# Constant multiplies on TensorE around the slot-table multiplies of a mixture-of-experts kernel

## The chip, the core and the metric

The kernel runs on one core of a Trainium2 chip. The metric is the device time of one execution in microseconds (us); lower is better. TensorE runs at one of two clock levels, 1.2 and 2.4 GHz; the profile gives the granted clock of a stretch as a share, 0.50 or 1.00.

## What is computed

A small recurrent cell runs over 32 time steps, its trace goes through an attention layer, and the result through eight experts of which each of the 1024 tokens takes two. The part that matters here is the last:

```python
logits = ht @ gate_w                       # 1024 tokens x 8 experts
top_vals, top_idx = jax.lax.top_k(logits, 2)
gates = softmax(top_vals)
for e in range(8):
    we = sum(gates * (top_idx == e))
    ye = silu(ht @ w1[e]) * (ht @ w3[e]) @ w2[e]
    out = out + we[:, None] * ye
```

## The kernel before, in words

Five instruction streams are written out by hand, one for each engine and one for the DMA queue of SyncE, and they meet at semaphores. Each engine runs its stream strictly in the order written. The program goes through three stages: the recurrent cell (TensorE line L1143 and L1165, to 159 us), attention (L1231 with 128x256 tiles, L1308 and others, to 368 us), and the experts (from 396.8 us). Between attention and experts lies the routing, with which this text deals.

In the routing, VectorE works through a chain of some forty short operations, each of which waits for the one before it. It first makes a mask of the chosen experts. TensorE multiplies the mask with a triangle and with ones into bank 2 (L1372, L1373), which gives running counts. VectorE turns the counts into a slot for each of 2048 token choices (L1008 to L1041), and then builds two sets of maps: `tile_maps` (L1041 to L1049) and, in two halves, `at_place` (L1052, twice; each half increments `placed`). TensorE waits for each half and multiplies the maps in sixteen steps into bank 3 (L1378): the first eight steps need the first half, the last eight the second. While that goes on, VectorE works out which expert each tile of 128 slots belongs to (L1057 to L1064). Then it waits for the sixteen multiplies, copies bank 3 (L1066) and casts the token numbers (L1067, `token_i`).

GpSimd waits for `token_i` and issues indirect DMAs that gather 128 rows of the normed tokens for a tile (L517). TensorE waits for the first gather and transposes the rows (L1389, `turn_rows`), ScalarE and VectorE split them into a high and a low part (L729, L1097), and TensorE then multiplies the first tile with its expert's weights: `up_half(0, 0)` and `up_half(0, 1)`, 24 multiplies of 448 columns (L1231, through the helper `products`). After them come the transposes of tile 1 (L1389 again), and then a loop over tile pairs with up multiplies (L1231), transposes of the hidden values (L1417) and down multiplies (L1428), the latter into bank 7, columns 0 to 255.

ScalarE meanwhile waits for the tile tables and writes the high parts of the second tile's weights (L704, four operations), ahead of its part of the first tile's rows (L729) in its own stream.

Bank 7 is used once in attention's first step (L1220, 163 us) and then not before the first down multiply of the loop. `ones` is a 128x128 block of the constant table, and the table's first 256 columns are the identity and the triangle; all are 32-bit floats.

Of the kernel before, what the change touches and what calls it, by code (L numbers as in the profile page):

```python
# [34 lines left out]
PAIR = 2 * P  # L35
# [5 lines left out]
QKV = (QK_HEADS + KVH) * HD  # L41
SLOT_TILES = (TOK * TOPK + E * (P - 1)) // P
TURNS = 3
EXPERT = 2 * DC * FF + FC * D
RAW = DC * QKV
ROOM = 14464
# [78 lines left out]
def constants():  # L125
# [24 lines left out]
    c[:, C_TOKEN:C_TOKEN + GROUPS] = np.arange(P)[:, None] + np.arange(GROUPS)[None, :] * P  # L150
    turn = np.arange(E + 1) % TURNS
    c[:, C_STEP:C_STEP + E] = turn[1:] - turn[:-1]
# [3 lines left out]
def build(nc, drive_in, x_tok, cond, coupling_t, coefs, bias, ln_w, ff_ln_w, wqkv, wo, gate_w, w1, w3, w2, table, out):  # L156
    ctx = ExitStack()
    with ctx:
        def sb(name, shape, dt=F32):
            return ctx.enter_context(nc.sbuf_tensor(name, shape, dt))  # L160
# [32 lines left out]
        const = sb("const", [P, C_END])  # L193
# [14 lines left out]
        def raw_piece(turn, q):  # L208

            h, m = divmod(q, 2)  # L210
            off = m * DC * FF
            at = turn * EXPERT + off
            v = work[:, at:at + DC * FF] if isinstance(turn, int) else work[:, ds(at, DC * FF)]
# [50 lines left out]
        ones = const[:, C_ONES:C_ONES + P]  # L264
# [23 lines left out]

        at = Room(work, TURNS * EXPERT)
        big = at.take(GROUPS * E * E)  # L290
# [39 lines left out]
        bank = [ctx.enter_context(nc.psum_tensor(f"bank{i}", [P, 512], F32)) for i in range(8)]  # L330
# [88 lines left out]
        def _(sp):  # L419
# [5 lines left out]
            for signal, lo, hi in ((in_first, 0, FIRST), (in_attn, FIRST, T)):  # L425
                if lo > 0:
                    sp.wait_ge(rk_mm, 4)
                for (dst, _, n), src in zip(PIECES, (wqkv, wo)):
                    sp.dma_start(dst[:, lo * n:hi * n], src.rearrange("p a n -> p (a n)")[:, lo * n:hi * n]).then_inc(signal, 16)
                if lo == 0:  # L430
                    sp.dma_start(drive[:, FIRST + 1:T, :], drive_in[:, FIRST + 1:T, :]).then_inc(in_drive, 16)
# [6 lines left out]
            def load(e):  # L438
                for m, (src, off, a, n) in enumerate(MATRICES):
                    if e > 0:  # L440
                        sp.wait_ge(in_expert[m], e * 16)
                    at = e % TURNS * EXPERT + off
                    sp.dma_start(work[:, at:at + a * n].rearrange("p (a n) -> p a n", a=a), src[e]).then_inc(in_expert[m], 16)
# [25 lines left out]
            sp.wait_ge(tiles_ok, 3)  # L469
            for e in range(TURNS, E):  # L470

                n = sp.value_load(ends_i[0:1, e - TURNS:e - TURNS + 1], min_val=1, max_val=SLOT_TILES)
                sp.wait_ge(y_mm, n + 1)
# [71 lines left out]
        def _(act):  # L545
# [195 lines left out]
            def raw_ready(s):  # L741
                e = act.value_load(tile_i[0:1, 0, ds(s, 1)], min_val=0, max_val=E - 1)
                turn = act.value_load(tile_i[0:1, 1, ds(s, 1)], min_val=0, max_val=TURNS - 1)
                for m in range(2):
# [382 lines left out]
        def _(pe):  # L1127
            mm = nc.tensor.matmul
# [89 lines left out]
            for u in range(PAIRS):  # L1218
                pe.wait_ge(spread_ok, u + 1)
                mm(bank[NORM_BANK[u]][:, 0:PAIR], const[0:B, C_ONES:C_ONES + P], spread[:, u * PAIR:(u + 1) * PAIR],  # L1220
                   start=True, stop=True).then_inc(ssq_ok, 1)
# [149 lines left out]
            n = GROUPS * E  # L1371
            mm(bank[2][:, 0:n], tri, flat, start=True, stop=True)  # L1372
            mm(bank[2][:, n:2 * n], ones, flat, start=True, stop=True).then_inc(cum_mm, 1)  # L1373


            for i in range(TOPK * GROUPS):
                pe.wait_ge(placed, TOPK + 2 + i // GROUPS + 1)
                last = mm(bank[3][:, 0:4 * (SLOT_TILES + 1)], at_place[:, i, :], tile_maps[:, :, i, :],  # L1378
                          start=(i == 0), stop=(i == TOPK * GROUPS - 1))
            last.then_inc(ids_mm, 1)  # L1380


            pe.wait_ge(tiles_ok, 3)
# [14 lines left out]
            def weights(turn, off, n):  # L1398
                return work[:, ds(turn * EXPERT + off, n)]

# [99 lines left out]
```

## Time and profile before

| | us |
|---|---|
| median of 3 runs | 617.97 |
| lowest, highest | 617.11, 619.77 |
| the profiled execution, whole time | 618.44 |
| its span, first to last instruction | 616.3 |
| TensorE busy in the span | 528.4 (86%) |
| VectorE / ScalarE / GpSimd busy | 405.3 / 316.5 / 126.5 |
| mean granted TensorE clock | 0.923 |

The profile was taken of one execution. In it a time like 386.94 counts from the first instruction. A row of the timeline gives a start, a duration, the engine, the source line and how many instructions were merged into it (x16); in brackets, how long the engine had been idle before it and what ended that. A multiply of 32-bit floats shows as two records on TensorE, one of the kernel's reduced-precision type (fp32r) as one. Busy times of TensorE count a record from its start to its modelled end, so back-to-back records overlap.

### The profile page before, as it was taken

The page shows a single profiled execution, that of the slowest core. Times are in us where ns is not written, and L with a number is a line of the kernel's source. Part 1 is how long each engine was busy: PE and PEld are TensorE (multiplying, and loading weights), DVE is VectorE, ACT ScalarE, POOL GpSimd, SP SyncE. Part 2 cuts the span into 40 slices and gives each one's busy share as a digit, 9 for nine tenths or more (in the row PEclk, how much of TensorE's full clock was granted, in tenths as well). Part 3 has the DMA queues.
Part 4 walks back from the last instruction along what each step waited for, and adds up shares of the span by engine and source line. Part 5 has one row for each costly group of instructions (what it writes and reads, how often), then busy time and mean ns, then how long its engine had stood idle before and what let it go on. Part 6 is the DMA issues. An engine that isn't in the chain of part 4 may idle for free.

```text
span 616.3 us, 31884 instructions
## 1 busy us (share of the span) xinstructions
PE 528.4 (86%) x13027; PEld 484.7 (79%) x13028; DVE 405.3 (66%) x971; ACT 316.5 (51%) x838; POOL 126.5 (21%) x97
## 2 busy tenths in 40 slices
PE   4999999999696698997986692599999999999992
PEld 4888888888586587987976692489999999999991
DVE  3666666666497846847747527568777877777770
ACT  4555555555563544545544412256666666666550
POOL 0000000000053430431420000203332332233222
PEclk9999999999797887997999765599999999999997
DMA  5700000000500000000007017005555931222113
GB/s 157 312 0 0 0 0 0 0 0 0 180 0 3 1 1 4 1 1 2 0 1 247 1 63 262 26 10 172 166 150 171 342 73 26 34 34 26 26 26 85
DMA packets 21483, 40.06 MB, mean 65 GB/s; under 512 B 1984, under 2 KB 15680, under 8 KB 21184
## 3 DMA queue, kind: packets, MB, share of 16 engines
q1 hardware_dynamic: 16992, 33.53, 15.5%
q0 software_dynamic: 4464, 6.16, 6.0%
q8 instruction: 18, 0.29, 0.2%
q14 instruction: 9, 0.07, 0.0%
HBM read 34.44 MB, written 6.29 MB: 66 GB/s over the span
## 4 chain that ended last, share of the span: by engine, by line
PE 73%; DVE 10%; issue 9%; ACT 4%; POOL 2%; DVEq 1%; POOLq 0%; ACTq 0%
PE bank L1231 23%; PE bank L1143 14%; PE bank L1428 11%; PE bank L1308 8%; PE bank L1165 6%; PE bank L1417 3%; DVE split_inputs L916 2%; DVE work L882 1%; POOL work L500 1%; DVE work L877 1%; PE bank L1293 1%; ACT split_inputs L646 1%; PE bank L1343 1%; PE bank L1304 1%; PE bank L1389 1%
## 5 line engine op out<-in xcount | busy, mean ns | idle before, releaser
L1231 PE MATMUL bank<-split_weights,split_inputs 128*128 128x448 f32 (+1 forms) x600 | 139.4, 382 | 2.5 <-DVE split_inputs L1097 2.1
L1231 PEld LDWEIGHTS bank<-split_weights,split_inputs 128*128 128x128 f32 x600 | 112.3, 191 | 13.9 <-ACT work L626 1.8
L966 DVE TENSOR_TENSOR split_weights<-work,split_weights 128x896 fp32r<-128x896 f32 x96 | 102.5, 1090 | 30.1 <-ACT split_weights L704 30.0
L1143 PE MATMUL bank<-work 128*32 128x64 f32 x5384 | 111.4, 224 | 10.2 <-ACT work L562 7.6
L500 POOL TENSOR_TENSOR work<-work 128x512 f32<-128x512 f32 x40 | 53.2, 1334 | 253.3 <-DVE work L882 253.3
L704 ACT ACTIVATE split_weights<-work 128x896 fp32r (+1 forms) x96 | 87.9, 945 | 31.4 <-issue 30.4
L1143 PEld LDWEIGHTS bank<-work 128*32 128x32 f32 x5384 | 86.8, 110 | 15.7 <-issue 7.8
L1428 PE MATMUL bank<-work 128*128 x322 | 73.4, 379 | 0.5 <-ACT work L739 0.5
L1231 PE MATMUL bank<-split_inputs,split_weights 128*128 128x256 f32 x480 | 69.3, 310 | 4.7 <-DVE split_inputs L872 3.8
L1231 PEld LDWEIGHTS bank<-split_inputs,split_weights 128*128 128x128 f32 x480 | 67.0, 218 | 6.0 <-issue 4.7
L574 ACT ACTIVATE work<-bank 128x64 f32<-128x64 f32 x256 | 43.3, 221 | 53.5 <-PE bank L1143 53.5
L540 POOL DMA_INDIRECT sum<-work,target_i x23 | 43.2, 1879 | 130.0 <-DVE work L1090 130.0
L626 ACT ACTIVATE work<-bank 64x512 f32<-64x512 f32 x80 | 47.4, 592 | 42.0 <-DVE work L877 40.7
L1428 PEld LDWEIGHTS bank<-work 128*128 128x128 f32 x322 | 59.3, 190 | 7.9 <-issue 0.8
L1165 PE MATMUL bank<-work 128*32 128x32 f32 x4096 | 59.8, 199 | 5.4 <-ACT work L574 5.4
L1165 PEld LDWEIGHTS bank<-work 128*32 128x32 f32 x4096 | 46.8, 112 | 12.1 <-ACT work L574 10.2
L1308 PE MATMUL bank<-split_weights,split_inputs 128*128 128x256 f32 x384 | 50.3, 293 | 0.0
L1308 PEld LDWEIGHTS bank<-split_weights,split_inputs 128*128 128x128 f32 x384 | 48.9, 201 | 0.0
L882 DVE TENSOR_TENSOR work<-work,const 128x512 f32<-128x512 f32 x40 | 41.0, 1030 | 9.3 <-ACT work L626 9.3
L517 POOL DMA_INDIRECT work<-normed_rows,token_i x24 | 27.0, 1125 | 74.6 <-DVE target_i L1071 58.9
L916 DVE TENSOR_TENSOR split_inputs<-bank,split_inputs 128x512 fp32r<-128x512 f32 x32 | 19.8, 681 | 24.5 <-ACT split_inputs L646 24.5
L807 DVE SCALAR_TENSOR_TENSOR work<-work,bank 128x64 f32<-128x64 f32 x96 | 21.2, 221 | 22.0 <-ACT work L574 17.4
(143 smaller groups left out, 583.0 us busy)
## 6 DMA issues: line engine op xcount, KB each, us to landing
work<-w SPq DMA_DIRECT2D x24, 896.0 KB, 6.7
work<-wqkv SPq DMA_DIRECT2D x1, 2688.0 KB, 10.8
work<-wo SPq DMA_DIRECT2D x1, 1792.0 KB, 14.7
normed_rows<-trace SPq DMA_DIRECT2D x1, 1024.0 KB, 10.6
drive<-drive_in SPq DMA_DIRECT2D x1, 864.0 KB, 6.0
work<-x_tok SPq DMA_DIRECT2D x1, 768.0 KB, 4.7
sum<-drive SPq DMA_DIRECT2D x1, 768.0 KB, 3.8
work<-wqkv SPq DMA_DIRECT2D x1, 384.0 KB, 4.2
```

The lines of the kernel that those rows point to most:

```text
L500: tt(rotated(hp), by_head(rope_a[:, hp % ROPE_BUFFERS, :]), by_head(swapped[:, hp % ROPE_BUFFERS, :]), ALU.add).then_inc(rot_ok, 1)
L540: nc.gpsimd.indirect_dma_start(out=sum_dram, out_offset=bass.IndirectOffsetOnAxis(ap=target_i[:, s:s + 1], axis=0), in_=y_sb[:, s % 2, :], ...
L574: nc.scalar.activation(out, src, func, **kw).then_inc(rk_act, 1)
L626: nc.scalar.activation(swapped[64 * half:64 * half + 64, hp % ROPE_BUFFERS, :], src, ACT.Copy).then_inc(swap_ok, 1)
L704: nc.scalar.activation(up_piece(par, q, 0), raw_piece(turn, q), ACT.Copy).then_inc(up_high, 1)
L882: tt(by_t(half), by_t(half), sin_b, ALU.mult).then_inc(b_ok, 1)
L966: tt(up_piece(par, q, 1), raw_piece(turn, q), as_f32(up_piece(par, q, 0)), ALU.subtract).then_inc(up_low, 1)
L1143: last = mm(bank[to][own, 0:W], scale_of[scale][:, own], x, start=start, stop=stop, skip_group_check=True)
L1165: mm(bank[SUM_BANK[k]][j * B:(j + 1) * B, to * B:(to + 1) * B], coupling_sb[:, c, at_col:at_col + B], tanh_sb[:, c * B:(c + 1) * B], start ...
L1231: last = mm(out, stat_of(a), move_of(b), start=(at == 0), stop=(at == n - 1))
L1308: last = mm(bank[3][:, 0:D], o_hl[:, a, h, :], wo_hl[:, b, h, :], start=False, stop=(h == H - 1 and a == 1), skip_group_check=True)
L1428: last = mm(bank[7][:, 0:D], hidden_t[:, f, :], weights(turn, 2 * DC * FF + f * D, D), start=(f == 0), stop=(f == FC - 1))
```

## The change

A helper `keep_busy(n)` issues `n` multiplies of the constant `ones` with 256 columns of the constant table into bank 7, with no wait and no signal. It is called with 18 after the counting multiplies, ahead of the wait for the first half of `at_place`, and with 10 behind the sixteen map multiplies, ahead of the wait for the first gathered rows. Nothing reads what they write. No other engine's stream changes.

```diff
+BUSY = (18, 10)
...
             mm(bank[2][:, n:2 * n], ones, flat, start=True, stop=True).then_inc(cum_mm, 1)
 
+            def keep_busy(n):
+                for _ in range(n):
+                    mm(bank[7][:, 0:PAIR], ones, const[:, 0:PAIR], start=True, stop=True)
+
+            keep_busy(BUSY[0])
             for i in range(TOPK * GROUPS):
                 pe.wait_ge(placed, TOPK + 2 + i // GROUPS + 1)
                 last = mm(bank[3][:, 0:4 * (SLOT_TILES + 1)], at_place[:, i, :], tile_maps[:, :, i, :],
                           start=(i == 0), stop=(i == TOPK * GROUPS - 1))
             last.then_inc(ids_mm, 1)
+            keep_busy(BUSY[1])
 
             pe.wait_ge(tiles_ok, 3)
```

On TensorE the stretch from the last gate logits to the first expert's multiplies stands in a row like this before (line, operation, output and inputs, size, count; `mask` and `split_weights` hold the routing's mask and maps there):

```order
L1343 MATMUL bank<-gate_sb,work 128x8 x4
L1372 MATMUL bank<-mask,const 128x64
L1373 MATMUL bank<-mask,const 128x64
L1378 MATMUL bank<-split_weights 128x96 x16
L1389 MATMUL bank<-const,work 128x128 x2
L1231 MATMUL bank<-split_weights,split_inputs 128x448 x24
```

and like this after it, where the file's lines are one to seven higher:

```order
L1344 MATMUL bank<-gate_sb,work 128x8 x4
L1373 MATMUL bank<-mask,const 128x64
L1374 MATMUL bank<-mask,const 128x64
L1379 MATMUL bank<-const 128x256 x18
L1384 MATMUL bank<-split_weights 128x96 x16
L1379 MATMUL bank<-const 128x256 x10
L1396 MATMUL bank<-const,work 128x128 x2
L1232 MATMUL bank<-split_weights,split_inputs 128x448 x24
```

The two new rows stand on either side of the sixteen map multiplies; everything else keeps its place.

## Rows read from the trace of the kernel before

**Rows 1.** The page's second part: granted TensorE clock in 40 equal slices, in tenths

```profile
PEclk9999999999797887997999765599999999999997
```

**Rows 2.** Busy time by stretch: stretch, length, PE, PEld, DVE, ACT, POOL, PEclk, DMA

```profile
376.70:387.00 10.30, 0.07 (x2) 0.06 (x1) 9.49 (x26) 0.00 (x0) 0.00 (x0) 0.50 0.49 164
391.00:395.10 4.10, 0.00 (x0) 0.00 (x0) 2.79 (x7) 3.47 (x4) 2.45 (x2) 0.50 0.10 32
396.80:401.50 4.70, 4.70 (x13) 4.17 (x14) 0.95 (x1) 0.54 (x1) 0.83 (x1) 0.50 0.12 31
401.60:403.90 2.30, 2.30 (x13) 2.09 (x12) 1.62 (x2) 0.55 (x1) 0.00 (x0) 1.00 0.00 0
411.00:606.00 195.00, 193.56 (x1026) 175.43 (x1024) 147.03 (x196) 118.24 (x171) 64.19 (x42) 1.00 0.37 99
```

**Rows 3.** Timeline of TensorE from the counts to tile 1: start, us, instruction [idle before]

```profile
376.08 0.64 PE L1373 MATMUL bank<-mask,const 128*128 128x64 f32 x2
386.94 3.65 PE L1378 MATMUL bank<-split_weights 128*128 128x96 f32 x16 [10.23 <-DVE split_weights L1052]
395.19 0.66 PE L1389 MATMUL bank<-const,work 128*128 128x128 f32 x2 [4.60 <-issue]
396.78 7.33 PE L1231 MATMUL bank<-split_weights,split_inputs 128*128 128x448 f32 x24 [0.93 <-DVE split_inputs L1097]
403.95 0.38 PE L1389 MATMUL bank<-const,work 128*128 128x128 f32 x2
```

**Rows 4.** Timeline of VectorE over the map multiplies

```profile
385.67 2.35 DVE L1052 TENSOR_TENSOR split_weights<-place,const 128x1024 fp32r<-128x1024 f32 x2
...
389.56 0.16 DVE L1064 CAST ends_i<-cnt 128x8 uint32<-128x8 f32 x1
390.63 0.26 DVE L1066 COPY slot_maps<-bank 128x96 f32<-128x96 f32 x1 [0.90 <-PE bank L1378]
390.92 0.18 DVE L1067 CAST token_i<-slot_maps 128x24 uint32<-128x24 f32 x1
```

**Rows 5.** Gather to split: GpSimd's L517 in 390 to 400 us (first, last start), timelines

```profile
L517 POOLq MOVE  x3: 29/29/29, 391.2 to 395.9; - x3
...
391.30 3.47 ACT L704 ACTIVATE split_weights<-work 128x896 fp32r x4 [15.08 <-issue]
...
392.07 1.27 POOL L517 DMA_INDIRECT work<-normed_rows,token_i  x1 [58.94 <-DVE target_i L1071]
...
395.89 0.38 ACT L729 ACTIVATE split_inputs<-bank 128x256 fp32r<-128x256 f32 x1 [1.12 <-PE bank L1389]
...
396.30 0.42 DVE L1097 TENSOR_TENSOR split_inputs<-bank,split_inputs 128x256 fp32r<-128x256 f32 x1 [1.38 <-ACT split_inputs L729]
```

**Rows 6.** Steps at either clock: timelines, and L1428 at 411.3 (min/median/max ns, first to last start)

```profile
162.65 0.63 PE L1220 MATMUL bank<-work,const 32*128 32x256 f32 x1
...
163.07 0.63 PE L1220 MATMUL bank<-work,const 32*128 32x256 f32 x1
...
L1428 PE MATMUL bank<-work x14: 379/379/381, 411.4 to 414.2; 128*128 x14
...
407.99 0.93 PE L1417 MATMUL bank<-const,work 128*128 128x128 f32 x7
408.67 2.68 PE L1231 MATMUL bank<-split_weights,split_inputs 128*128 128x448 f32 x12
...
411.18 0.38 PE L1389 MATMUL bank<-const,work 128*128 128x128 f32 x2
```

**Rows 7.** Stretches of TensorE alone: stretch, length, PE busy, PEclk, DMA share, GB/s

```profile
341.10:346.90 5.80, 5.80 (x50) 0.50 0.01 3
351.80:353.70 1.90, 0.00 (x0) 1.00 0.00 0
354.40:360.80 6.40, 6.40 (x32) 0.50 0.43 147
404.40:405.40 1.00, 0.00 (x0) 1.00 0.00 0
```

## The prediction

> **What bounds the kernel now.** I read the page's slices first: the granted clock is full nearly everywhere, with a hole between attention and experts [rows 1]. Then busy time by stretch [rows 2]. From 411 to 606 us TensorE is busy 193.56 of 195 us at full clock: the experts' loop is bound by TensorE, so whatever reaches the loop earlier ends the kernel earlier by as much. Ahead of it TensorE does nothing for 10.2 us while VectorE is busy 9.49 of 10.3 us, nothing again while the gather runs, and then multiplies 4.7 us without a pause at half clock before the clock rises. So two things set the moment at which the loop starts: a chain VectorE - map multiplies - VectorE - gather - transposes, and the clock of what TensorE does in it. The timelines give the chain link by link [rows 3 to 5]: the map multiplies run 386.94 to 390.59, VectorE has waited 0.90 us for them, `token_i` is done at 391.10, GpSimd moves at 391.2 and issues the gather at 392.07, the transposes begin at 395.19, the 24 multiplies at 396.78, tile 1's transposes at 403.95.
>
> **The prices of a step** [rows 6]. A 32-bit multiply is two records, and the records of 256 columns follow each other by 0.215 us at full clock (L1428: 14 from 411.4 to 414.2, 2.8/13) and by 0.42 at half (L1220, 162.65 to 163.07). The new ones have the same columns and type, so I take these prices. One new multiply is then 0.43 us at full and 0.85 at half clock. The 128-column step of L1417 comes every 0.11 us at full clock, (0.93 - 0.27)/6, a pair of transposes takes 0.38, and twelve up multiplies take 2.51 (408.67 to 411.18).
>
> The Trainium skill ("TensorE: Matmul & The Clock Gate", Back-to-back issue gap) gives a spacing of N/1.2 ns at the low clock, N/2.4 + 2.5 at the high. An estimate by that for 256 columns is 213 and 109 ns for one multiply, a quarter of the rows' price; by it the first burst would be over after 18 x 0.213 = 3.8 us, at 380.6, and the sum would be that of the fourth rival below. The rows decide: four times that, as two records of twice that.
>
> **The first burst, 18 multiplies (36 records).** It starts behind the counts, at 376.72 [rows 3]. The clock is at half there [rows 2]. When does it rise? After the stop at 391 to 395 it rose about 4.75 us after dense work began (396.78 to some 401.5) [rows 2]; elsewhere it was still at half after 5.8 us of busy TensorE, of which the first part was short steps [rows 7]. I take 4.75, with 0 and 6 as ends. Then 4.75/0.42 = 11 records at half and 25 x 0.215 = 5.4 us at full: the burst ends at 386.9. With 0 it ends at 384.5, with 6 at 387.4 (14 at half, 22 x 0.215). The first map step can start at 386.94, so the burst is hidden behind VectorE's chain, 0.5 us late at worst. That costs nothing either: the second half of the maps comes only at 388.02 (385.67 + 2.35) [rows 4], and VectorE looks at the result only at 389.72 (below), so all sixteen steps at full clock, 1.9 us, may begin as late as 387.8. If the cover were gone, each us past 387.8 would cost a us.
>
> **The map multiplies at full clock.** Before, 16 steps took 3.65 us at half clock. L1378 at full clock isn't in the trace; L1417's steps with weights of the same width take 0.11 us there, and half of its own spacing at half clock is the same, (3.65 - 0.41)/15/2 = 0.11, where 0.41 is the length of one record; even at 0.16 a step, midway to its price at half clock, the sum below would not change. The second eight start at 388.05 and end at 388.05 + 8 x 0.11 + 0.16 = 389.1. VectorE is with other work until 389.72 [rows 4], so its wait of 0.90 us goes and L1066 starts at 389.75: **0.87 us gained**, and no more, since VectorE's own tables are late next. `token_i` is done at 390.23. From there GpSimd and the DMA are as before, 4.09 us from `token_i` to the first transpose (391.10 to 395.19): rows at 394.32. GpSimd's first move at 391.2, right behind `token_i`, says that it waits for nothing else.
>
> **The second burst, 10 multiplies.** It stands behind the maps and ahead of the wait for the gather: 388.93 + 20 x 0.215 = 393.2. The gather covers it by 1.1 us. At half clock it would take 8.4 us and end at 397, 2.7 behind the rows. Behind it on TensorE wait the transposes, and for those everything.
>
> **Transposes and split.** At full clock the pair takes 0.38 instead of 0.66 us: 394.70. ScalarE's four weight copies run to 391.30 + 3.47 = 394.77 whatever TensorE does [rows 5], so L729 starts at 394.80 instead of 395.89. That is 1.09 us, 0.87 + 0.28 less 0.06 for ScalarE. The split takes the same as before, and the 24 multiplies start at 395.69.
>
> **The 24 multiplies at full clock.** They took 7.17 us (396.78 to 403.95); at full clock 2 x 2.51 = 5.02. **2.15 us gained**, if the clock holds over the gap from 393.4 to 395.7, in which TensorE has two pauses of 0.9 and 1.0 us with the transposes between. A pause over 404.4 to 405.4 kept the clock; one that lasted at least from 351.8 to 353.7 kept it for that long, but by 354.4 it was lost [rows 7]. I take it that it holds. Had the clock risen in the kernel before after 3 or 6 us instead of 4.75, the gain here would be 1.35 or 2.7, since 2.15 us lost in 4.75 us at half clock are 0.45 for each; those are the ends, as the moment of the rise may differ from run to run.
>
> **Sum.** 0.87 + 0.28 - 0.06 + 2.15 = 3.24 us, with 1.09 + 1.35 = 2.4 and 1.09 + 2.7 = 3.8 as ends. Tile 1's transposes start at 400.7, and from there each step waits for one of this chain (weights, tables and the first three experts are in place), so all of it reaches the end. Against the profiled execution's 618.44 that is 615.2. That execution lies 0.47 above the median of the runs; against the median it is 614.7. I say 615.0. 0.5% is about what a measurement of this kernel can tell from no change, 3.09 us here, so the forecast lies on that border.
>
> **Rivals.**
> - *The clock falls in the gap before the 24 multiplies.* Then they start 1.09 us early and take 7.17 as before: 618.44 - 1.09 = 617.3; if it falls or returns midway, some 616.5. For it: the two pauses sum to 1.9 us, as much as the pause after which the clock was lost [rows 7]. Against: the transposes lie between them.
> - *The head start isn't passed on*, because the gather lands when it did before: 615.2 + 0.87 = 616.1. For it: SyncE's or other transfers might set the landing. Against: the DMA share in that stretch is 0.10 [rows 2].
> - *Slower: the constants don't raise the clock.* TensorE was busy for all of 354.4 to 360.8 at half clock [rows 7], and through the maps as well. Then the first burst takes 36 x 0.42 = 15.1 us, to 391.9; the maps end at 395.5, 4.9 late, the second burst runs from 395.3 to 403.7, the transposes start 8.5 us late, and the time is 627. It decides from a burst that ends after 388.7 (390.59 less 1.9), which by the same working is a rise later than 8.7 us after the start. Against: those busy stretches were short steps, while the new ones are of the shape of L1428's, with which the loop runs at full clock throughout [rows 2].
> - *The bursts are too short to do anything*: at one record a multiply the first takes at most 18 x 0.42 = 7.6 us and ends by 384.3, TensorE stops again for 2.6 us or more ahead of the maps, the clock falls as after 351.8, the second burst ends by 394.8, and the chain is as before: 618.4. Against: L1220 shows two records for each source multiply.
>
> **How the numbers follow.** Forecast 0.60, of which 0.36 beyond 0.5% faster and 0.24 within; clock lost in the gap 0.20; head start lost 0.10; slower 0.06; no effect 0.04. Faster: 0.36 and a little of the second rival, 0.37. Slower: 0.06. The rest, 0.57, is within 0.5%. The range goes from 613.7 (the median less 3.8, and 0.5 for its own uncertainty) to 617.4 (the first rival at its full price); it leaves out the last two rivals and tails, under 0.2.
>
> **What would show it.** Right: the clock at full before 384 us and until the loop; the new multiplies as 56 records, ended by 387.8 and 393.5; the map steps 0.11 us apart with no wait of L1066 on them; L1066 at 389.75, the transposes near 394.3, the 24 multiplies in 5.0 us. Wrong: L1378 starting after 388, L1389 waiting for nothing but the burst, or a half-clock stretch behind 394.

## The result and the profile after

| | before | after |
|---|---|---|
| median, us (22 runs each) | 618.48 | 615.48 |
| lowest to highest, us | 616.42 up | 612.16 to 617.91 |
| ratio of the times (95% interval) | | 0.9949 (0.9934 to 0.9964) |
| the profiled execution, us | 618.44 | 616.44 |
| its span, us | 616.3 | 614.4 |
| mean granted clock | 0.923 | 0.945 |

The kernel is 0.5% faster, about 3 us; the forecast was 615.0, and the gain lies on the border of 0.5% on which the forecast had put it. One run of before, of 1694.89 us, is left out of the ratio. Without it the median of before is 617.97, 2.5 us above the median of after; the means lie 3.2 us apart.

The profiled executions differ by only 2.0 us, and that has to be understood first. The counting multiplies began at 375.60 in the trace of before and at 377.04 in the trace of after, although nothing ahead of them changed. So the readings below are taken from the start of the counting multiplies (L1373 after, L1372 before). TensorE's timeline of after answers to [rows 3] (start, us, instruction, idle before):

```profile
377.04 0.69 PE L1373 MATMUL bank<-mask,const 128*128 128x64 f32 x2 [1.95 <-DVE mask L999]
377.94 10.22 PE L1379 MATMUL bank<-const 128*128 128x256 f32 x36
388.39 2.23 PE L1384 MATMUL bank<-split_weights 128*128 128x96 f32 x16 [0.23 <-DVE split_weights L1053]
390.46 4.55 PE L1379 MATMUL bank<-const 128*128 128x256 f32 x20
395.63 0.41 PE L1396 MATMUL bank<-const,work 128*128 128x128 f32 x2 [0.63 <-issue]
397.01 5.13 PE L1232 MATMUL bank<-split_weights,split_inputs 128*128 128x448 f32 x24 [0.96 <-DVE split_inputs L1098]
401.97 0.38 PE L1396 MATMUL bank<-const,work 128*128 128x128 f32 x2
```

Both bursts are there, as 36 and 20 records. The pause ahead of the maps has shrunk from 10.23 to 0.23 us, that ahead of the transposes from 4.60 to 0.63; the maps take 2.23 instead of 3.65 us, the 24 multiplies 4.96 to the next transposes instead of 7.17. VectorE, GpSimd and ScalarE behind the maps, answering to [rows 4] and [rows 5]:

```profile
391.01 0.17 DVE L1065 CAST ends_i<-cnt 128x8 uint32<-128x8 f32 x1
391.08 0.25 DVE L1067 COPY slot_maps<-bank 128x96 f32<-128x96 f32 x1
391.37 0.18 DVE L1068 CAST token_i<-slot_maps 128x24 uint32<-128x24 f32 x1
...
392.52 1.26 POOL L518 DMA_INDIRECT work<-normed_rows,token_i  x1 [57.89 <-DVE target_i L1072]
392.75 3.47 ACT L705 ACTIVATE split_weights<-work 128x896 fp32r x4 [15.09 <-issue]
...
396.13 0.36 ACT L730 ACTIVATE split_inputs<-bank 128x256 fp32r<-128x256 f32 x1
```

The copy of the maps has no idle time ahead of it: VectorE's wait of 0.90 us is gone and the copy follows its own tables. The clock, by stretches of TensorE's work (stretch, length, PE busy, PEclk, DMA share, GB/s), answering to [rows 2]:

```profile
377.90:382.40 4.50, 4.50 (x13) 0.50 1.03 334
382.50:388.10 5.60, 5.60 (x27) 1.00 0.11 37
388.40:390.60 2.20, 2.16 (x17) 1.00 0.00 0
395.05:395.60 0.55, 0.00 (x0) 1.00 0.01 0
396.05:397.00 0.95, 0.00 (x0) 1.00 0.45 121
397.00:401.90 4.90, 4.89 (x24) 1.00 0.10 30
409.00:604.00 195.00, 193.57 (x1026) 1.00 0.38 99
```

The first burst begins at half clock and the clock rises under it, about 4.5 us in. From there it stays full through the maps, both pauses and the 24 multiplies. The bursts don't lengthen VectorE's chain ahead of the maps: `at_place` begins 10.08 us after the start of the counting multiplies (387.12 less 377.04), and 10.07 in the kernel before. The loop is as full as before (193.57 of 195 us against 193.56), so nothing is given back in it. Link by link, from the start of the counting multiplies:

| | before | after | difference | forecast |
|---|---|---|---|---|
| VectorE's copy of the maps | 15.03 | 14.04 | 0.99 | 0.87 |
| first transposes | 19.59 | 18.59 | 1.00 | 0.87 |
| the 24 multiplies | 21.18 | 19.97 | 1.21 | 1.09 |
| tile 1's transposes | 28.35 | 24.93 | 3.42 | 3.24 |

The last line, from the counts to tile 1's transposes, is called the interval below. From its end to the span's end both traces take 212.4 us, so what the interval gains, the kernel gains.

### The profile page after: what moved, and what is told of

It is laid out like the page before. It is cut to its first block, busy times and chain, and to the rows that moved or that the text cites. A ratio compares the mean times of both kernels' runs of the same rounds, so it can differ in the third digit from the quotient of the medians.

```text
span 614.4 us, 31996 instructions
## 1 busy us (share of the span) xinstructions
PE 537.0 (87%) x13083; PEld 491.7 (80%) x13084; DVE 406.3 (66%) x971; ACT 317.0 (52%) x838; POOL 127.9 (21%) x97
## 4 chain that ended last, share of the span: by engine, by line
PE 69%; DVE 11%; issue 10%; ACT 5%; POOL 2%; DVEq 1%; POOLq 0%; ACTq 0%
PE bank L1232 21%; PE bank L1144 14%; PE bank L1435 11%; PE bank L1166 6%; PE bank L1309 6%; PE bank L1424 3%; DVE split_inputs L917 2%; DVE work L883 2%; POOL work L501 2%; DVE work L878 2%; PE bank L1294 1%; PE bank L1271 1%; PE bank L1344 1%; ACT split_inputs L647 1%; ACT work L627 1%
## 5 line engine op out<-in xcount | busy, mean ns | idle before, releaser
L1232 PE MATMUL bank<-split_weights,split_inputs 128*128 128x448 f32 (+1 forms) x600 | 137.0, 377 | 2.6 <-DVE split_inputs L1098 2.1
L1232 PEld LDWEIGHTS bank<-split_weights,split_inputs 128*128 128x128 f32 x600 | 110.5, 188 | 13.2 <-ACT work L627 1.4
L1232 PE MATMUL bank<-split_inputs,split_weights 128*128 128x256 f32 x480 | 66.9, 303 | 4.3 <-DVE split_inputs L873 3.4
L1232 PEld LDWEIGHTS bank<-split_inputs,split_weights 128*128 128x128 f32 x480 | 64.7, 211 | 5.3 <-issue 4.1
L1309 PEld LDWEIGHTS bank<-split_weights,split_inputs 128*128 128x128 f32 x384 | 48.8, 200 | 0.0
L883 DVE TENSOR_TENSOR work<-work,const 128x512 f32<-128x512 f32 x40 | 42.2, 1058 | 9.9 <-ACT work L627 9.9
L878 DVE TENSOR_TENSOR work<-bank,const 128x512 f32<-128x512 f32 x40 | 26.9, 683 | 14.2 <-PE bank L1232 13.9
```

The lines of the kernel that those rows point to most:

```text
L883: tt(by_t(half), by_t(half), sin_b, ALU.mult).then_inc(b_ok, 1)
L1232: last = mm(out, stat_of(a), move_of(b), start=(at == 0), stop=(at == n - 1))
L1309: last = mm(bank[3][:, 0:D], o_hl[:, a, h, :], wo_hl[:, b, h, :], start=False, stop=(h == H - 1 and a == 1), skip_group_check=True)
```

## Experiments

A few tenths of a per cent are hard to tell by times that spread over 4 us and more; the interval in each trace tells them, and the times stand beside it. Ratios are to the kernel before. Each kernel's edit is against the changed kernel, but for the last two, where each is against the kernel ahead of it.

**Only the first burst, and only the second.**

```diff
-BUSY = (18, 10)
+BUSY = (18, 0)
```

> Only the first burst (18 multiplies), none behind the maps. Measured on one interval of the trace, from the start of the counting multiplies to the start of tile 1's transposes: 28.35 us in the kernel before, 24.93 with both bursts. My theory (two separate gains: 1.0 us from the map multiplies at full clock, 2.4 from transposes and the 24 multiplies at full clock): the first stays, the clock is lost while TensorE waits over 4 us for the gather, so the interval is about 27.3 and the 24 multiplies take about 7 us; whole time about 617.4 against 618.5 of before. Rival (the first burst alone brings it, the clock holds through the gather): interval about 25.0, 24 multiplies in 5.0 us.

TensorE's timeline, and stretches with the clock in the third column from the right:

```profile
374.71 0.69 PE L1373 MATMUL bank<-mask,const 128*128 128x64 f32 x2 [1.95 <-DVE mask L999]
...
393.32 0.66 PE L1396 MATMUL bank<-const,work 128*128 128x128 f32 x2 [5.02 <-issue]
394.92 6.42 PE L1232 MATMUL bank<-split_weights,split_inputs 128*128 128x448 f32 x24 [0.93 <-DVE split_inputs L1098]
401.17 0.38 PE L1396 MATMUL bank<-const,work 128*128 128x128 f32 x2
...
388.30:390.90 2.60, 0.00 (x1) 1.00 0.00 0
391.00:393.30 2.30, 0.00 (x0) 0.50 0.19 57
...
394.90:397.70 2.80, 2.78 (x8) 0.50 0.15 47
397.80:401.10 3.30, 3.30 (x18) 1.00 0.00 0
```

The transposes begin 18.61 us after the counts, as with both bursts (18.59): the earlier gather belongs to the first burst alone. Then the clock is lost in the pause of 5.02 us; the transposes take 0.66 us again and the 24 multiplies 6.25. The interval is 26.46: nearer to my 27.3 than to the rival's 25.0, with the clock back after 2.8 us of the 24 multiplies and not after 4.75. The time was 617.46 against 618.67 us, ratio 0.9986 (0.9962 to 1.0009).

```diff
-BUSY = (18, 10)
+BUSY = (0, 10)
```

> Only the second burst (10 multiplies), none ahead of the maps. My theory: the maps run at half clock as before (16 steps in 3.65 us), the burst starts at half clock behind them, some 11 of its 20 records cost 0.42 us and the rest 0.215, so it ends 6.5 us later, about 1.9 us after the rows have landed; the transposes wait for it, but run with the 24 multiplies at full clock: interval 28.35 + 1.9 - 0.3 - 2.15 = 27.8 (26.8 to 29.5 by the moment at which the clock rises), time about 618. Rival (the burst is hidden behind the gather whatever the clock): transposes no later than before, interval about 25.9, time about 616.1.

```profile
377.01 0.69 PE L1373 MATMUL bank<-mask,const 128*128 128x64 f32 x2 [1.95 <-DVE mask L999]
...
388.35 3.65 PE L1384 MATMUL bank<-split_weights 128*128 128x96 f32 x16 [10.23 <-DVE split_weights L1053]
391.80 6.85 PE L1379 MATMUL bank<-const 128*128 128x256 f32 x20
398.49 0.38 PE L1396 MATMUL bank<-const,work 128*128 128x128 f32 x2
399.80 5.22 PE L1232 MATMUL bank<-split_weights,split_inputs 128*128 128x448 f32 x24 [0.93 <-DVE split_inputs L1098]
404.86 0.38 PE L1396 MATMUL bank<-const,work 128*128 128x128 f32 x2
```

The same ten multiplies that took 4.55 us now take 6.85, because they start at half clock: it is granted 0.50 from 391.80 to 396.40, and 1.00 behind that. The transposes have no idle time ahead of them: they wait for the burst, and come 21.48 us after the counts, 1.89 later than in the kernel before. The 24 multiplies run at full clock (5.06) and pay that back: interval 27.85, expected 27.8, the rival's was 25.9. The time was 616.65 us, ratio 0.9989 (0.9965 to 1.0014). So neither burst does it alone: one trace each shows 1.9 and 0.5 us of the interval against 3.4 together. The second burst is hidden behind the gather only at the clock to which the first has brought TensorE.

**How much cover the first burst has.**

```diff
-BUSY = (18, 10)
+BUSY = (20, 10)
```

> First burst of 20 multiplies instead of 18, second of 10. My theory (the cover ahead of the second eight map multiplies and VectorE's tables, 0.9 us past the arrival of the first maps, is real): the maps start up to 0.7 us later, VectorE's copy no later than right behind its own tables, and the interval from the counts to tile 1's transposes stays 24.9. Rival (each us of burst past the first maps costs a us): 25.6.

The maps start 11.63 us after the counts (375.95 to 387.58), 0.28 later than with 18. The interval is 24.94 (to 400.89), and VectorE's copy comes 14.05 us after the counts, with 18 multiplies 14.04: the delay costs nothing, as the second half of the maps and VectorE's own tables come later anyway. Its one time, 615.05 us, is like the changed kernel's.

```diff
-BUSY = (18, 10)
+BUSY = (26, 10)
```

> First burst of 26 multiplies instead of 18, second of 10. My theory: 8 more multiplies at full clock are 3.45 us; the burst ended 0.23 us before the first maps were there, so the maps start 3.2 us later, all sixteen in one row, 2.0 us; VectorE's copy starts 2.6 us later than with 18 and all behind it as well: interval 24.93 + 2.6 = 27.5, time about 618.1 where 18 give 615.5. Rival (the second burst's cover behind the maps takes it up, or VectorE's tables do): interval at most 26.

```profile
377.46 0.69 PE L1373 MATMUL bank<-mask,const 128*128 128x64 f32 x2 [1.95 <-DVE mask L999]
...
378.37 13.74 PE L1379 MATMUL bank<-const 128*128 128x256 f32 x52
391.75 2.07 PE L1384 MATMUL bank<-split_weights 128*128 128x96 f32 x16
...
404.90 0.38 PE L1396 MATMUL bank<-const,work 128*128 128x128 f32 x2
...
393.86 0.26 DVE L1067 COPY slot_maps<-bank 128x96 f32<-128x96 f32 x1 [2.26 <-PE bank L1384]
```

Here the burst is too long, and it shows as a wait of 2.26 us that VectorE's copy has for the maps. The copy comes 16.40 us after the counts instead of 14.04, and the interval is 27.44, expected 27.5. This is the last step of the slower rival, from a burst that is too long to the time: the copy comes 2.36 us later, and the interval grows by 2.51. The time was 617.71, ratio 0.9973 (0.995 to 0.9995).

**Whether the gap ahead of the 24 multiplies can lose the clock.**

```diff
-BUSY = (18, 10)
+BUSY = (18, 5)
```

> Both bursts, the second of 5 instead of 10. My theory: the burst ends 2.2 us earlier, so TensorE stops for about 2.8 us ahead of the rows and 1.0 behind the transposes; the kernel before lost the clock over such a stop, so it is lost here too, at the transposes or shortly after the 24 multiplies have begun: 24 multiplies in 6.5 to 7.2 us instead of 4.96, interval 26.5 to 27.4, time about 617. Rival (any burst behind the maps keeps the clock): 24 multiplies in 5.0 us, interval 24.9, time as with 10.

```profile
372.50 0.69 PE L1373 MATMUL bank<-mask,const 128*128 128x64 f32 x2 [1.95 <-DVE mask L999]
...
391.08 0.42 PE L1396 MATMUL bank<-const,work 128*128 128x128 f32 x2 [2.76 <-issue]
...
398.79 0.38 PE L1396 MATMUL bank<-const,work 128*128 128x128 f32 x2
...
388.30:391.00 2.70, 0.02 (x1) 1.00 0.17 49
391.05:391.90 0.85, 0.42 (x2) 1.00 0.00 0
392.05:395.40 3.35, 2.93 (x8) 0.50 0.23 72
395.45:398.70 3.25, 3.25 (x18) 1.00 0.00 0
```

With half the burst TensorE pauses 2.76 us, does the transposes still at full clock, and has lost it when the 24 multiplies start. The interval is 26.29, a little under the 26.5 to 27.4 of my theory; the rival's was 24.9. So the second burst is needed for its length and not only as work behind the maps: the rival of the clock lost in the gap is a real mechanism, which ten multiplies keep away. The time was 615.8, ratio 0.9968 (0.9945 to 0.9991); that can't be told from the changed kernel's, while the interval can.

**The changed kernel itself, twice more,** beside the kernels of the next paragraphs.

> The changed kernel itself, beside the two with more bursts. Both theories: interval from the counts to tile 1's transposes 24.9 to 25.2 where the clock holds over the gap ahead of the 24 multiplies, and up to 26.5 where it falls there; time about 615.5, 0.995 of before.

> The changed kernel once more, beside the one with bursts everywhere. Both theories: interval 24.9, time 0.994 to 0.995 of before; a fall of the clock in the gap ahead of the 24 multiplies, if this execution shows one, would give 26 to 27.

Intervals 24.94 (375.69 to 400.63) and 25.04 (375.74 to 400.78), times 615.01 and 615.1 us, ratios 0.994 (0.9921 to 0.996) and 0.9949 (0.9929 to 0.9969). The clock held over the gap in all three traces of the changed kernel.

**The same in more waits.** If a filled wait keeps the clock, other half-clock stretches should go the same way. The first kernel adds bursts at the end of attention; what TensorE writes there goes to banks that no one is reading.

```diff
-BUSY = (18, 10)
+BUSY = (22, 10)
+TAIL = (3, 6, 5, 4, 3)
...
+            def keep_busy(n, b=7):
+                for _ in range(n):
+                    mm(bank[b][:, 0:PAIR], ones, const[:, 0:PAIR], start=True, stop=True)
...
             turn_probs(u, 0)
+            keep_busy(TAIL[0], 2)
             mix_values(u, 0, projected=False)
             turn_probs(u, 1)
+            keep_busy(TAIL[1], 2)
             mix_values(u, 1)
             project_out(u, 0)
+            keep_busy(TAIL[2], 1)
             gate_logits(0)
             project_out(u, 1)
+            keep_busy(TAIL[3], 1)
             gate_logits(1)
+            keep_busy(TAIL[4], 1)
```

> Bursts in five more waits of TensorE, at the end of attention: 3 multiplies ahead of the first mixing of the last pair, 6 ahead of the second, 5 and 4 ahead of the two groups of gate logits, 3 ahead of the counting multiplies (banks 2 and 1); the first burst of the change grows to 22, since it would then start at full clock. In the traces so far that stretch, from the first transposes of the last pair to the counting multiplies, takes 39.8 to 42.3 us, with half clock for 14 to 27 of them. My theory (TensorE is on the path there and the clock holds when the waits are filled): the clock stays full, the half-clock stretches get back 0.45 us each where TensorE is dense and less where others set the pace, some 4 to 6 us off that stretch, 35 to 37 us, and the counts to tile 1 again 25: time about 611. Rival (VectorE and ScalarE set the pace of that stretch): no less than 39.5 us, time as with the change, about 615.5.

From the first transposes of the last pair (334.94) to the counts (369.53) it takes 34.59 us, where the kernel before takes 42.26 and the least of the other traces with that stretch unchanged was 39.8. I had expected 35 to 37, the rival no less than 39.5. The stretch of before, then that of this kernel with two behind it, from the maps and the second burst, and their timeline:

```profile
333.40:375.60 42.20, 30.79 (x225) 0.70 0.32 106
```

```profile
335.00:369.50 34.50, 31.64 (x266) 1.00 0.36 120
380.70:382.60 1.90, 1.84 (x15) 1.00 0.00 0
382.75:386.10 3.35, 3.35 (x10) 0.50 0.00 0
...
380.72 2.33 PE L1390 MATMUL bank<-split_weights 128*128 128x96 f32 x16 [0.98 <-DVE split_weights L1054]
382.85 6.17 PE L1333 MATMUL bank<-const 128*128 128x256 f32 x20
```

The clock is full to the end of attention, and the time is 610.74 us, ratio 0.9851 (0.9803 to 0.9898). But the counts-to-tile-1 interval was 25.68 and not 25: the first burst now starts at full clock, so even 22 multiplies end 0.98 us ahead of the maps, and 2.0 us into the maps the clock falls. The second burst then takes 6.17 us and the transposes wait for it.

The second kernel is the first with three bursts more, in attention's first pair.

```diff
+            keep_busy(7, 3)
             score(0, 0)
+            keep_busy(2, 3)
             score(0, 1)
...
                 project(u + 1, 6, 8)
+                if first:
+                    keep_busy(12)
                 mix_values(u, 0)
```

> As the kernel with bursts at the end of attention, and 7, 2 and 12 more multiplies in the three long waits of attention's first pair (ahead of the first and the second scores and of the first mixing). The traces show two half-clock stretches of 6.8 to 10.2 us there, between 190 and 222 us. My theory: they go, at 0.45 us for each us of dense work in them, 3 to 5 us more off: about 607. Rival: attention's first pair is paced by VectorE, ScalarE and GpSimd, which are busy through those waits, and no time is gained: as the kernel without these three.

The time is 605.25 us, ratio 0.978 (0.9749 to 0.9812), 5.5 less than without them; the profiled executions, 605.75 and 609.94, differ by 4.2. The stretch from the first projections (167.42, 167.04 without) to the output projection's first step (L1306: 224.82, 228.65) is shorter by just these 4.2 us, so the rival, by which other engines set the pace there and nothing is gained, is out. Its clock here and without:

```profile
188.00:222.00 34.00, 31.83 (x472) 1.00 0.01 2
```

```profile
188.00:222.00 34.00, 23.08 (x409) 0.75 0.01 2
```

The third kernel is the second with the pause ahead of the maps closed and with bursts around the norms ahead of attention.

```diff
-BUSY = (22, 10)
+BUSY = (24, 10)
...
+            keep_busy(4, 6)
             for u in range(PAIRS):
                 pe.wait_ge(spread_ok, u + 1)
                 mm(bank[NORM_BANK[u]][:, 0:PAIR], ...)
+            keep_busy(3, 6)
```

> As the kernel with bursts in all the waits, but 24 instead of 22 in the first burst of the change, and 4 and 3 more around the norm multiplies ahead of attention (bank 6). With 22 the burst began at full clock, ended 1.0 us ahead of the maps, and the clock fell 2.0 us into them, so the second burst of 10 ran longer than the gather and the interval from the counts to tile 1's transposes was 25.6 instead of 24.9. My theory (that pause lost the clock): two more multiplies close it, the clock holds, interval 24.8; and the half clock from 160 to 171 us goes, some 2 to 3 us; time about 602. Rival (the sixteen map steps themselves lose the clock where they follow a long burst, pause or not): interval 25.6 again.

```profile
365.29 0.43 PE L1389 MATMUL bank<-mask,const 128*128 128x64 f32 x2 [0.55 <-DVE mask L1000]
...
365.78 10.58 PE L1222 MATMUL bank<-const 128*128 128x256 f32 x48
376.48 2.23 PE L1396 MATMUL bank<-split_weights 128*128 128x96 f32 x16
378.54 4.55 PE L1222 MATMUL bank<-const 128*128 128x256 f32 x20
...
390.05 0.38 PE L1408 MATMUL bank<-const,work 128*128 128x128 f32 x2
```

No pause stands ahead of the maps, the second burst takes 4.55 us again, and the interval is 24.76, expected 24.8 against the rival's 25.6. So the maps don't lose the clock by themselves: it fell in the two traces with the pause of 0.98 us ahead of them and holds in this one without it. Around the norms, from 160 to 171 us, the mean clock is 1.00 instead of 0.53. The time is 601.83 us, ratio 0.9734 (0.9695 to 0.9773) to the kernel before: the fastest of this study, 2.2% under the changed kernel, which took 615.1 beside it.

## Why the prediction was right, and where it wasn't

- **What bounds the kernel.** As forecast: what the interval gained reached the end; the 212.4 us behind it are the same before and after, and lie between 212.0 and 212.8 in all the traces.
- **Prices.** In the trace after, the last 24 records of the first burst, each 0.38 us long, take 5.34 us from 382.82 on and so follow each other by 0.216 us ((5.34 - 0.38)/23). Seven of those ahead of the rise, each 0.63 long, take 3.19 us from 378.48 on, 0.43 apart ((3.19 - 0.63)/6). The forecast was 0.215 and 0.42, with two records for each multiply. So a multiply of 256 columns costs 0.43 us at full clock. The Trainium skill ("FP8 and Floating Point Precision", TensorE Precision Notes) has a true 32-bit multiply make four passes through the array. By the spacing in the Trainium skill ("TensorE: Matmul & The Clock Gate", Back-to-back issue gap) four passes of 256 columns are an estimate of 4 x 109 = 436 ns; the trace agrees, with 2 x 216 = 432.
- **When the clock rises.** 4.5 us into the burst (377.9 to about 382.45), forecast 4.75; in the six other traces whose first burst begins at half clock, 4.5 to 5.1. The burst ended 0.23 us ahead of the maps, in the two further traces of the same kernel 0.03; forecast within 0.1 of them.
- **The map multiplies.** 2.23 us at full clock. The gain of the copy was 0.99 instead of 0.87: this term was sized too low by 0.12. I let the copy begin where VectorE's last table ends, but it begins at 391.08, while that one still runs (391.01 + 0.17).
- **Transposes and split.** 0.21 us as forecast (0.22), with ScalarE's weight copies last, as forecast: they end at 396.22 and L730 begins at 396.13.
- **The 24 multiplies.** 2.21 us, forecast 2.15. This rests on the one trace of before, in which the clock rose 4.75 us into them. With the first burst alone and with five multiplies in the second it rose after 2.8 and 2.95 us; had it done so in the kernel before, the gain here would be about 1.3 us (6.25 less 4.96). No second trace of before settles it; the mean times, 3.2 us apart with 0.9 either way, allow both sums, 2.5 and 3.4.
- **The profiled execution.** Here the reckoning failed. 618.44 less 3.24 is 615.2, but the execution took 616.44, as its counting multiplies came 1.44 us later. Of these, 1.05 us were there already at the end of the recurrent cell (its last multiplies began at 158.70 before and 159.75 after), far ahead of the change. The sum was right for the interval, to 0.18 us; the median of 615.48 lies near the forecast, but times that spread by 4 us and more can't confirm the sum as finely. The forecast of 615.0 was itself a choice between 614.7 and 615.2.
- **The rivals.** The clock lost in the gap didn't happen with ten multiplies and does with five. Its price was set too high: with five the interval lost 1.4 us and not 2.2, since the clock was back 2.95 us into the 24 multiplies. The slower rival's step from the length of the burst to the time is shown by 26 multiplies; that constants don't raise the clock is refuted by the burst itself. The head start was passed on in full (0.99 at the copy, 1.00 at the transposes). The bursts weren't too short either: they are two records a multiply, 36 and 20, as forecast.
- **A mistake in the kernel's description above.** Bank 7 isn't idle through attention: `mix_values` writes banks 4 to 7 (`bank[4 + b]`). No term rested on it, since both bursts stand behind attention's last read of the bank, but bursts placed earlier had to go to other banks.

## What to carry to other kernels

Where TensorE waits for a chain of short operations and its clock falls, independent multiplies in the wait can pay twice: for what is dense behind the wait, and for short TensorE steps in the chain itself. Size each burst by the clock at which it will start and by when its successor's inputs arrive: here two multiplies more cost nothing, eight more cost 2.5 of 3.4 us, and a first burst that left a pause of 1 us ahead of the maps was followed by a loss of the clock. Read such a change from an interval inside the trace, not from one execution's time, and look for every half-clock stretch before stopping at one.

## What the runs showed of the hardware

- The spread of this kernel's times comes largely from the stages ahead of the change. In eight traces whose program is the same up to there (the kernel after and seven of the experiments), the counting multiplies began between 372.50 and 377.46 us, while the interval of the changed kernel varied by 0.11 us in its three traces and what comes behind it by 0.8 in all. One stretch shows it: the end of attention took 39.8 us in the trace with five multiplies and 42.2 in that of after, with the same instructions and a mean granted clock of 0.82 and 0.70.
- More filled waits don't make the clock certain. The fastest kernel's trace still has half-clock stretches, one of them at the end of attention, where its mean clock from 331 to 365 us was 0.90 and the kernel with fewer bursts had 1.00 over the like stretch.
- The kernels with one burst alone have intervals 1.9 and 0.5 us shorter than before, and times that can't be told from before (0.9986 and 0.9989, each 0.25% or 1.5 us either way). Ten runs beside some thirty don't resolve 0.3% or less in this kernel.
